# A two-layer gated cross-attention and mixture-of-experts kernel: the second half's expert choice is split, and its second part and its tables stand in the first expert stage

## What was changed

`choose` is cut into nine parts. In half 1 only the first eight tiles are chosen ahead of `experts(0)`. The tensor engine does `ranks(1, 0)` and a count over those eight tiles alone (`total(6, GC // 2)`) and goes on to `experts(0)`. The DVE makes slot bases from that first count (`counts_a`) and the positions of the first eight tiles, which POOL then scatters. In `experts(0)`, behind `y_out` and `h` of iterations 0 to 8, stand the nine parts of `choose(1, 1)`; the tensor engine has the ranks at the end of iteration 10 and the total at the end of iteration 11, with ACT's copies behind them; DVE iterations 12 to 19 make the second count, the positions of the other eight tiles (tokens beyond the slots that the first count gave go to slots behind all of the first ones) and the table; iterations 20 and 21 the sums of the chosen scores. The shared MLP's pieces move to iterations 20 to 39, the layer-1 weights to the later quads, two loads a quad, and POOL waits for the second positions ahead of its ninth tile and moves the slot table behind its ninth and eleventh.

```diff
-        SHARED = 1
+        SHARED = 20
+        RANKS_AT, TOTAL_AT = 10, 11
...
-                        if q == 2:
-                            sp.wait_ge(t_rw, CHUNKS)
+                        if q == 6:
+                            sp.wait_ge(t_rw, CHUNKS + 1)
                             sp.wait_ge(t_nsc, CHUNKS)
...
-                        if q >= 3:
-                            dst, name = (W1E, "w1e") if q % 2 else (W2E, "w2e")
-                            part = slice((q - 3) // 2 * 4, (q - 3) // 2 * 4 + 4)
-                            sp.dma_start(dst[:, part, :], a[name][:, part, :]).then_inc(ld_l, 16)
+                        if q >= 7:
+                            part = slice((q - 7) * 4, (q - 7) * 4 + 4)
+                            for dst, name in ((W1E, "w1e"), (W2E, "w2e")):
+                                sp.dma_start(dst[:, part, :], a[name][:, part, :]).then_inc(ld_l, 16)
...
-                    if t == 1:
+                    if c and t == 2 * G:
+                        pool.wait_ge(t_rw, CHUNKS + 1)
+                    if t == 1 + 2 * G * c:
                         pool.wait_ge(t_te, c + 1)
...
-                    if t == 3:
+                    if t == 3 + 2 * G * c:
...
-                choose(c, 0, 2)
-                choose(c, 0, 3)
-                if c:
-                    choose(c, 1)
-                else:
+                choose(c, 0, range(5, 7))
+                choose(c, 0, range(7, 9))
+                if c == 0:
...
+            def counts_a():
+                whole = RB[:, 256:256 + E].bitcast(U32)
+                dve.wait_ge(t_rout, NRK + 2)
+                S.step(v.tensor_scalar(whole, end, P - 1.0, None, ALU.add))
+                S.step(v.tensor_scalar(whole, whole, 7, None, ALU.logical_shift_right))
+                S.step(v.tensor_copy(nt, whole))
+                S.step(v.tensor_tensor_scan(end_a, NT[:, 3, :], nt, 0.0, ALU.mult, ALU.add))
+                S.step(v.tensor_tensor(base, end_a, nt, ALU.subtract))
+                S.step(v.tensor_scalar(base_a, base, -float(P), BIG, ALU.mult, ALU.add))
...
+            def counts_b(part):
+                whole = RB[:, 256:256 + E].bitcast(U32)
+                if part == 0:
+                    dve.wait_ge(t_rout, NRK + 4)
+                    S.done(v.tensor_scalar(thr, nt, float(P), None, ALU.mult))
...
+            def positions_of(h, part=0):
+                n = 2 * G
...
+                if h and part == 0:
+                    S.step(v.tensor_tensor(t8(RC), t8(RA), spread(thr), ALU.is_ge))
+                    S.step(v.tensor_tensor(t8(RC), t8(RC), spread(diff), ALU.mult))
+                if h == part:
+                    S.step(v.tensor_tensor(t8(RA), spread(base_a), t8(RA), ALU.subtract))
+                    if h:
+                        S.step(v.tensor_tensor(t8(RA), t8(RA), t8(RC), ALU.add))
+                if part == 2 * h:
+                    S.step(v.tensor_tensor(t8(RA), t8(RA), SELB[:, n * h:n * (h + 1), :], ALU.mult))
+                    for t in range(n * h, n * (h + 1)):
+                        ins = v.max(t16(RK[:, 0:TC * 8])[:, t, :], t16(RA)[:, t, :])
+                    S.step(ins)
...
+                last = CHUNKS - 1
                 if not c:
-                    last = CHUNKS - 1
-                    slot_counts(last)
-                    positions(last)
-                    eight_positions()
-                    rows_of_positions(last)
-                    slot_table(last)
+                    counts_a()
+                    positions_of(0)
+                    rows_of_positions(last, 0, 2 * G)
+
+                def second_choice(k):
+                    if 0 <= k < 9:
+                        choose(last, 1, (k,))
+                    elif k in (TOTAL_AT + 1, TOTAL_AT + 2):
+                        counts_b(k - TOTAL_AT - 1)
+                    elif k in (TOTAL_AT + 3, TOTAL_AT + 4, TOTAL_AT + 5):
+                        positions_of(1, k - TOTAL_AT - 3)
+                    elif k == TOTAL_AT + 6:
+                        rows_of_positions(last, 2 * G, TC)
+                    elif k in (TOTAL_AT + 7, TOTAL_AT + 8):
+                        table_of_both(k - TOTAL_AT - 7)
+                    elif k in (TOTAL_AT + 9, TOTAL_AT + 10):
+                        chosen_scores(last, k - TOTAL_AT - 9)
...
-                    if not c and k == 1:
-                        chosen_scores(CHUNKS - 1)
+                    if not c:
+                        second_choice(k)
...
                 else:
                     logits(1)
-                    ranks(0)
-                pe.wait_ge(t_sel, (c + 1) * (GC // 2))
-                mm(PS[:, 6, 0:E], ONB[:], CSB[:, GC, :], start=True, stop=True).then_inc(t_rank, 1)
-                ranks(1)
+                    ranks(c, 0)
+                    pe.wait_ge(t_s, 2 * CHUNKS)
+                    total(6, GC // 2)
...
+                    elif k == RANKS_AT:
+                        ranks(CHUNKS - 1, 1)
+                    elif k == TOTAL_AT:
+                        pe.wait_ge(t_rout, NRK + 3)
+                        total(7, GC)
```

More of the change, by code:

```diff
@@ L1412, in mlp @@
                 x(lo + 2)
-                choose(c, 0, 0)
-                choose(c, 0, 1)
+                choose(c, 0, range(0, 2))
+                choose(c, 0, range(2, 5))
                 x(lo + 3)
@@ L1454, in routed_z, with choose @@
                 ins.then_inc(r_z, 1)
-            def choose(c, h, part=None):
+            def choose(c, h, parts=range(9)):
                 n = 2 * G
@@ L1474, in choose @@
                 one_ = RB[:, 256:256 + 2 * E].rearrange("p (g e) -> p g e", g=2)
-                if part in (None, 0):
+                if 0 in parts:
                     dve.wait_ge(t_s, c * 2 + h + 1)
@@ L1491, in choose @@
                     S.step(v.tensor_tensor(g12[:, :, 0:NG], g12[:, :, 0:NG], gl3, ALU.add))
+                if 3 in parts:
                     for t in range(n):
@@ L1495, in choose @@
                     S.step(v.memset(g83[:, :, TOPG:NG], GONE))
+                if 4 in parts:
                     for t in range(n):
@@ L1504, in choose @@
                     S.step(ins)
+                if 6 in parts:
                     for t in range(n):
@@ new lines, in table_of_both @@
+            def table_of_both(part):
+                n = SLOTS // 2
+                sums = NT[0:n, 0, 0:4]
+                if part == 0:
+                    for i, e in enumerate((end_a, end)):
+                        for j in range(2):
+                            w = RB[0:n, 512 + 64 * (2 * i + j):576 + 64 * (2 * i + j)]
+                            ins = v.tensor_scalar(w, e[0:n], CON[0:n, C_SLOT + j:C_SLOT + j + 1], None, ALU.is_le)
+                    S.step(ins)
+                else:
+                    S.step(v.tensor_reduce(sums, RB[0:n, 512:768].rearrange("p (j e) -> p j e", j=4), AX_X, ALU.add))
+                    wrap = NT[0:n, 0, 4:6]
+                    S.step(v.tensor_scalar(wrap, sums[:, 0:2], float(E), -float(E), ALU.is_ge, ALU.mult))
+                    S.step(v.tensor_tensor(wrap, wrap, sums[:, 0:2], ALU.add))
+                    v.scalar_tensor_tensor(TE[0:n, CHUNKS - 1, :], sums[:, 2:4], E - 1.0, wrap, ALU.min,
+                                           ALU.add).then_inc(t_te, 1)
@@ L1563, in eight_positions, with rows_of_positions @@
                 S.done(ins)
-            def rows_of_positions(c):
-                pos = POS[:, c * TC * TOPK:(c + 1) * TC * TOPK]
-                slot, r4 = (RB[:, 128 * i:128 * (i + 1)].bitcast(U32) for i in range(2))
+            def rows_of_positions(c, lo=0, hi=TC):
+                m = (hi - lo) * TOPK
+                pos = POS[:, (c * TC + lo) * TOPK:(c * TC + hi) * TOPK]
+                slot, r4 = (RB[:, 128 * i:128 * i + m].bitcast(U32) for i in range(2))
                 S.wait()
-                S.step(v.tensor_scalar(pos, RK[:, 0:TC * 8], -1.0, BIG, ALU.mult, ALU.add))
+                S.step(v.tensor_scalar(pos, RK[:, lo * TOPK:hi * TOPK], -1.0, BIG, ALU.mult, ALU.add))
                 S.done(v.tensor_scalar(slot, pos, 7, G - 1, ALU.logical_shift_right, ALU.bitwise_and))
@@ L1674, in _, with ranks, total @@
             pe.wait_ge(ld_c, 32)
+            def ranks(c, h):
+                flat = SELB[:, :, :].rearrange("p t e -> p (t e)")
+                pe.wait_ge(t_sel, c * (GC // 2) + h + 1)
+                if h:
+                    pe.wait_ge(t_rout, c * NRK + 1)
+                for i in (2 * h, 2 * h + 1):
+                    dst = PS[:, 7, i % 2 * G * E:(i % 2 + 1) * G * E]
+                    mm(dst, UPB[:], flat[:, G * E * i:G * E * (i + 1)], start=True, stop=False)
+                    if i:
+                        mm(t3(dst), ONB[:], CSB[:, i:i + 1, :].to_broadcast([P, G, E]), start=False, stop=False)
+                    for t in range(1, G):
+                        ins = mm(t3(dst)[:, t:G, :], ONB[:],
```

(11 more changed lines are left out.)

70 lines of the change are left out of this document (50 added, 20 removed).

## What the kernel has to compute

```python
scores = sigmoid(x @ gate_w.T)                      # 64 experts
choice = scores + gate_bias
group_scores = sum of the best 2 in each of 8 groups of 8 experts
keep the best 4 groups; topk_idx = the best 8 experts among them
topk_w = scores[topk_idx] / (sum + 1e-20) * 2.5
out = sum over the 8 chosen experts e of topk_w[e] * mlp_e(x)  +  shared_mlp(x)
```

## The kernel as it stood

| | |
|---|---|
| median of 3 runs | 1191.06 us (1190.71 to 1192.42) |
| the profiled execution's own time | 1186.61 us |
| its span, first to last instruction | 1184.8 us |
| tensor engine busy | 1067.3 us, 90% |
| DVE busy | 843.0 us, 71% |
| ACT busy | 629.8 us, 53% |
| POOL busy | 508.3 us, 43% |
| mean granted tensor-engine clock | 0.958 of full |
| chain that ended last | PE 68%, DVE 23%, issue 4%, ACT 4%, DMA 1% |

### Profiler output for the unedited kernel

One profiled execution on the slowest core, in us unless ns is written; L12 is line 12 of the kernel. 1 busy time (PEld: TensorE's weight loads), 2 busy tenths in 40 slices (PEclk: granted clock), 3 DMA queues, 4 the chain that ended last, 5 costly groups with the idle time before them and its releaser, 6 DMA issues.

```text
span 1184.8 us, 20171 instructions
## 1 busy us (share of the span) xinstructions
PE 1067.3 (90%) x6232; PEld 744.7 (63%) x6232; DVE 843.0 (71%) x2816; ACT 629.8 (53%) x1077; POOL 508.3 (43%) x520
## 2 busy tenths in 40 slices
PE   4999998975999998749999979898889999999998
PEld 2556665643556665548899969898785445444443
DVE  5988887768888886796445536679664988888643
ACT  3556664533656664424445525445436667776775
POOL 0000000000777774007777767777625777771000
PEclk9999999978999999959999989999998999999999
DMA  9999100000111114114568756666644544554231
GB/s 277 314 285 325 79 1 1 1 0 1 45 50 52 54 52 102 32 54 145 189 204 252 253 191 194 186 196 190 184 149 172 195 140 140 183 204 164 122 146 55
DMA packets 104414, 165.21 MB, mean 139 GB/s; under 512 B 13423, under 2 KB 63063, under 8 KB 99673
## 3 DMA queue, kind: packets, MB, share of 16 engines
q1 hardware_dynamic: 87806, 130.39, 33.5%
q0 software_dynamic: 16512, 33.59, 9.6%
HBM read 94.46 MB, written 69.47 MB: 138 GB/s over the span
## 4 chain that ended last, share of the span: by engine, by line
PE 68%; DVE 23%; issue 4%; ACT 4%; DMA 1%; SPq 0%; DVEq 0%; ACTq 0%
PE PS L1895 8%; PE PS L1912 6%; PE PS L727 6%; PE PS L717 6%; PE PS L1725 5%; PE PS L1715 4%; PE PS L1692 4%; PE PS L1708 4%; PE PS L1687 4%; PE PS L1887 3%; PE PS L1904 3%; PE PS L1700 2%; PE PS L1786 2%; DVE sb_A L550 2%; PE PS L1779 2%
## 5 line engine op out<-in xcount | busy, mean ns | idle before, releaser
L961 POOL DMA_INDIRECT sorted_rows<-sb_XR,sb_POS x256 | 247.2, 966 | 447.1 <-PE PS L1700 297.2
L980 POOL DMA_INDIRECT sb_Y<-sorted_out,sb_POS x256 | 258.6, 1010 | 116.1 <-issue 68.3
L1615 DVE TENSOR_TENSOR sb_A<-PS,sb_A 128x512 f32<-128x512 f32 x96 | 66.2, 690 | 111.6 <-PE PS L1912 111.4
L1895 PE MATMUL PS<-sb_WGU,sb_A 128*128 x768 | 135.9, 321 | 0.0
L727 PE MATMUL PS<-sb_A,sb_RT 128*128 128x512 f32 x256 | 131.8, 599 | 3.7 <-DVE sb_A L550 3.6
L550 DVE SCALAR_TENSOR_TENSOR sb_A<-sb_A,sb_RW 128x512 f32<-128x512 f32 x124 | 84.9, 688 | 61.9 <-ACT sb_A L399 61.3
L1895 PEld LDWEIGHTS PS<-sb_WGU,sb_A 128*128 128x128 f32 x768 | 120.0, 196 | 0.0
L717 PE MATMUL PS<-sb_WGU,sb_RT 128*128 128x512 f32 x224 | 115.7, 598 | 0.0
L1912 PE MATMUL PS<-sb_RW,sb_A 88*128 x768 | 105.8, 282 | 10.7 <-DVE sb_A L1615 10.5
L393 ACT ACTIVATE sb_A<-PS,sb_A 128x512 f32<-128x512 f32 x128 | 87.3, 682 | 48.2 <-PE PS L717 47.2
L1912 PEld LDWEIGHTS PS<-sb_RW,sb_A 88*128 88x128 f32 x768 | 99.5, 197 | 14.2 <-issue 14.1
(11 more groups left out here) (296 smaller groups left out, 1960.1 us busy)
## 6 DMA issues: line engine op xcount, KB each, us to landing
sb_RW<-routing SPq DMA_DIRECT2D x31, 1024.0 KB, 7.5
sorted_rows<-sb_RT SPq DMA_DIRECT2D x2, 12288.0 KB, 77.8
sb_A<-sorted_rows SPq DMA_DIRECT2D x96, 256.0 KB
sorted_out<-sb_A SPq DMA_DIRECT2D x96, 256.0 KB
sb_WGU<-in_wgu SPq DMA_DIRECT2D x1, 5664.0 KB, 61.1
sorted_rows<-sb_XR,sb_POS POOLq DMA_INDIRECT x256
sb_Y<-sorted_out,sb_POS POOLq DMA_INDIRECT x256
sb_RW<-in_wd SPq DMA_DIRECT2D x1, 2816.0 KB
```

What stands on the lines that cost most here:

```text
L961: pool.indirect_dma_start(out=xs[c], in_=XR[:, t, :], in_offset=None, out_offset=bass.IndirectOffsetOnAxis(ap=POS[:, b * TOPK + k:b * TOPK ...
L980: pool.indirect_dma_start(out=GBUF[r][:, k * D:(k + 1) * D], out_offset=None, in_=ys[c], in_offset=bass.IndirectOffsetOnAxis(ap=POS[:, b * ...
L1895: ins = mm(gu_bank[i % 2][:, t, 0:1 + 2 * EI], EXT[i % 2][:, t * P:(t + 1) * P], WGU[:, e[t], :], start=True, stop=True)
```

## On the chip

The edit saved 0.93% of the run time.

The changed kernel takes 1179.95 us (median of 6 runs, 1177.43 to 1182.58), the kernel before 1190.88 in the same comparison (6 runs, 1187.38 to 1192.42): a ratio of 0.9907, 95% interval 0.9892 to 0.9923. The gain is 10.9 us; 10.8 had been forecast.

A forecast was written before the change was run, and what follows sets the result against it. The prediction took PE's wait for the DVE's second choice ahead of the first expert stage as the time to remove: -12.6 + 0.6 + 1.2 = -10.8, so 1191.06 becomes 1180.3 us, range 1177.8 to 1184.6.

The forecast's parts named there:

- The hole ahead of the stage: PE's wait for the DVE's choose(1, 1) before experts(0) goes; gu(2) comes 12.6 us earlier.
- The two ends that I gave for `gu(2)`: Ahead of the stage: 12.1 us earlier if PE's clock stays low as long as before, 13.1 if back sooner.
- The stage itself: From gu(2) to the last gu: shared piece +0.9, scores' sums -1.1, ranks and total +0.8, together +0.6 us.
- The DVE's pieces at nothing: In iterations 0 to 21 the DVE's pieces fit its idle time and slack, so they cost 0.
- The highest lag: Pieces of choose(1, 1) in experts(0): piece minus 1.37 us idle, added along iterations, reaches 0.9 us.
- a cover of 1.19: In each iteration of experts(0): the 1.19 us between the end of the DVE's y_out and PE's need of it.
- The rivals in which the DVE holds PE, in part or with a loss: In experts(0): partly, gain 6 to 9.5 us, chance 0.08; DVE as bound with a loss, 1200 at twice as long, 0.04.
- The scatters late at the end: End of experts(0): scatters land at 690.1, SP could go on at 688.9, so experts(1) starts 1.2 us late (0 to 5).
- Extensions of the scatters: POOL's scatters in experts(0) wait for DVE operations on two SBUF operands: 2.7 us in all (0 to 5).
- The landing: After the last scatter's issue at the stage's end: 2.5 us until landed, between nothing and 4.0.
- scatters that end after 690: At the end of experts(0): a sign that the prediction is wrong; the last scatter was expected near 687.6.
- The rival of POOL in full: End of experts(0): extensions 5 us and landing 4, scatters done at 693.9, gain 7, 1184 us; chance 0.13.

The follow-up runs named there:

- The experiment that puts the choice back: Changed kernel with all of the second choice ahead of the stage again, behind the first rows: 1191.52 us, ratio 1.0015 to the kernel before.
- the changed kernel's second profile: The changed kernel run once more with nothing changed: 1179.43 us, ratio 0.9891 to the kernel before.
- The dense kernel: Changed kernel with the second choice's nine parts in iterations 0 to 4, two in each of the first four: 1182.24 us, ratio 0.9911 to before.
- the kernel with two inputs: Changed kernel plus a 512-column DVE operation on two SBUF inputs in each of iterations 22 to 41: 1182.75 us, ratio 0.9919 to before.

## Review

### Why the prediction was right

**The hole ahead of the stage.** Forecast: first transpose 11.2 us earlier, `h(0)` 13.0, first scatter 12.1, `gu(2)` 12.1 to 13.1. Measured from the ranks matmul: 11.5, 13.1, 12.2, 13.1. The experiment that puts the choice back names the choice as the cause of nearly all of it. The two ends that I gave for `gu(2)` are both in the runs: 13.1 with the clock back early in this profile, 12.0 in the changed kernel's second profile, where it stayed at the lower level through `gu(1)`.

**The stage itself.** Forecast +0.6 us, measured -0.1. Two things were mis-sized, and both stand in PE's timeline of before:

```profile
538.48 1.09 PE L1926 MATMUL PS<-sb_Y,sb_SGW 128*88 128x512 f32 x2 [0.43 <-ACT sb_A L1154]
...
540.28 1.37 PE L1895 MATMUL PS<-sb_WGU,sb_A 128*128 x8
...
545.47 1.36 PE L1895 MATMUL PS<-sb_WGU,sb_A 128*128 x8
```

From `gu(2)` to `gu(3)` were 540.28 - 536.66 = 3.62 us, with the shared piece and a wait of 0.43 for ACT; after, without either, it is 2.31 (525.89 to 528.20). The piece is 0.86 of the difference, and the other 0.45 was in no term. And the interval in which the scores' sums held PE was 545.47 - 540.28 = 5.19, 1.36 over one with a shared piece; I took the bracket of 1.13 alone. The ranks and the total are as forecast: two iterations of 3.76 and 3.02 in place of 2.97. With that the sum is +0.86 - 1.36 + 0.84 - 0.45 = -0.1.

**The DVE's pieces at nothing.** Right: PE waits for no `y_out` in the stage. The highest lag was forecast at 0.9 of a cover of 1.19; the trace has 1.19 - 0.45 = 0.74. The dense kernel shows where the cover ends, and loses the 3.6 us that the same rule gives. The rivals in which the DVE holds PE, in part or with a loss, are out.

**The scatters late at the end.** The mechanism was right, its sizes were not. Extensions of the scatters: 2.7 forecast, 2.1 measured here and 1.5 in the changed kernel's other three profiles. I had costed an operation of T us at T x T / 2 in 1.26 us, 0.19 for 0.70; the added operations cost 0.12 each, and the last section says why. The gap behind the ninth scatter, 2.2 us here and 1.5 to 2.1 in the other profiles, was in no term. So the last scatter was issued 174.97 behind the ranks matmul, where 173.3 was forecast (687.6). The landing was taken as 2.5 and is 1.3 (691.59 to 692.92; up to 1.8 in other profiles). And the stores were forecast 12.0 us earlier and came 13.2 earlier in this profile. Together SP waited 2.85 us in place of 1.2. The errors nearly cancel: -13.2 + 2.85 is -10.4 for SP, -10.6 for T, where -10.8 was forecast. In a later profile the stores came last and T was the same within a us. This is in part why the sum held better than its terms: beyond the point where the stores meet the scatters, an earlier stage is worth nothing, and a later one costs little. That the extension and the landing, both taken too long, made up for a gap that nobody had foreseen is luck, and so is a forecast within 0.1 us of the median: the interval alone leaves 9.2 to 12.9 for the gain.

The prediction named scatters that end after 690 as a sign of its being wrong. In the profile the last one is issued by 691.59 and landed by 692.92. Less the 2.30 us by which everything ran late, these are 689.3 and 690.6, so the sign is met or not by a hair, by which end is meant; it points at the gap that was missing from the sum.

**The rival of POOL in full** (7 us gained) was the nearest; the scatters' list came 4.5 longer of its 5, though half of that is the gap and not the extensions, and with a landing of 1.3 in place of 4.

### What to carry to other kernels

Work of another engine that stands ahead of a pipelined stage can be cut and put into its iterations one piece at a time; what counts is each piece against the engine's idle time an iteration, plus the slack of what it delays, with the lag carried from piece to piece, not the sum of busy times. Then look for what kept its own length when the stage moved forward: here POOL's list of scatters, which had ended 3.9 us ahead of the last store and, after, held the next stage. Once two ends meet, both have to be shortened; the cheapest us were found, by the profile, in the order of two small matmuls at POOL's start.

### What the runs showed of the hardware that was not expected

How long a scatter is held can be read to a hundredth. Over all fourteen traces 42 scatters started with 0.2 us or more left of a DVE operation of 0.68 us on two SBUF operands. Each took longer by what was left of the operation less 0.12 to 0.14 us: 0.64 left, 0.51 longer (604.23 in the kernel with two inputs); 0.50 left, 0.37 longer; 0.23 left, 0.10 longer. The 17 that started with 0.16 or less left took at most 0.03 longer. An operation that began behind the scatter's start did nothing to it (81 scatters). By that an operation of 0.68 costs 0.56 x 0.56 / 2 in 1.26 us, 0.12 on average, which is what the twenty added ones measured.

A scatter that meets a DVE operation may meet the next ones too. Two scatters and an extension are 2 x 1.26 + 0.45 = 2.97 us, which is one iteration, so that three times in a row every second scatter met an operation of `positions_of` at the same phase (568.83, 571.80, 574.77, each 0.1 us behind it). The average over independent phases that the prediction used doesn't hold within such a run, though the sum came near.

In all thirteen traces of kernels with the split choice POOL had a gap behind the ninth scatter of half 1, of 1.5 to 2.2 us beyond its usual 0.30; where the table's two DMAs left POOL's list, a second one of 1.5 to 1.9 us came up near its end in all three. The trace of before, whose list has a table DMA in the ninth place, shows neither. The first gap goes with the place in the list, which is also the same time behind the first scatter (11.1 to 11.6 us); no run tells these apart. In the kernel with the choice ahead the gap lies from 534.60 to 536.42; in that time the core's DMA engines moved 32 packets of the scatters' own queue and nothing else, and no packet of the queues that load instructions stands between 521.5 and 548.5. So neither other traffic nor a recorded load of instructions makes it. The cause is open.

The rest of the span behind T, the same instructions in all kernels, took from 479.0 to 483.6 us over fourteen profiles. Its length goes with the granted clock: the mean is 0.97 in the four profiles of 479.0 to 479.4 us and 0.96 in the ten of 481.5 to 483.6. Ahead of the stage the clock returned at different moments (0.73 granted from 522 to 524 us here, 0.50 in the same stretch of the changed kernel's second profile). Behind T it also fell in one profile where it did not in another: 112 to 116 us behind T it was 1.00 in the kernel before and 0.58 in the changed one, at the same instructions. A single pair of profiles can therefore hide or feign some 4 us.
